# Image 0 of an attention kernel: combinations turned by DMA, heads 2 and 3 moved ahead, one load cut in two

## The chip, the core and the metric

The kernel runs on one core of a Trainium2 chip. The core has a matrix engine (TensorE, PE in the profile; its weight loads are listed apart as PEld), VectorE (DVE), ScalarE (ACT), GpSimd (POOL), and SyncE (SP), whose instruction queue issues all the DMAs here. The engines run side by side and wait for each other only through semaphores. The metric is the device time of one execution in microseconds (us).

## What is computed

Attention over eight images of 32 x 32 pixels with 256 channels and four heads, each head 256 wide, an output projection, and the input added back:

```python
xf = x.reshape(B, -1, C)                                  # 8 x 1024 x 256
qkv = jnp.einsum('bnc,cd->bnd', xf, W_qkv).reshape(B, -1, h, 3 * C)
q, k, v = jnp.split(qkv, 3, axis=-1)
atten = jax.nn.softmax(jnp.einsum('bihd,bjhd->bijh', q, k) * C ** (-0.5), axis=2)
res = jnp.einsum('bijh,bjhd->bihd', atten, v).reshape(B, -1, h * C)
res = jnp.einsum('bnd,dc->bnc', res, W_out) + b_out + xf
```

## The kernel before

**The algebra.** Keys and values are never formed. For each head, A = Wq Wk^T and M = Wv Wout are made once (a_product and m_product on PE). Scores of an image x are then (x A) x^T, and the result is the softmax weights times x, times M. Each 32-bit operand is split into a high and a low 16-bit half (ACT writes the high half, DVE the low one), and each product is three 16-bit matmuls: high*high, high*low, low*high. Products over 2 x 2 blocks are made with seven block products instead of eight. So an image is needed in four blocks as it stands and in four combinations of blocks, each turned (channels on the partitions), each in two halves; all of it lies in x_turn.

**The stages.** The program takes 32 pairs of image and head. Each has two halves of queries, each of those two units u. A unit is one row of seven score products, named "1", "2", "6", "5", "7", "4", "3" in the order of PE; ACT copies running sums out of PSUM (copy), DVE joins them with a running maximum (join), ACT makes two exponentials (exps: the high half, then the full one with its row sum), DVE subtracts (probs_part), and SP turns the probabilities by DMA (turn_tile) for PE to weigh with (weigh). In later pairs, weigh, the next queries and the output product stand between the score products and fill PE.

**The start, where the change is.** The order on each engine is written out by hand, and each engine works through its own list; a wait holds up all that stands behind it on that engine. SP: two halves of image 0 (L247), the four heads' query and key weights (load_head, L244), then four DMA transposes of image 0's plain halves (L255), each as soon as DVE has split that quarter; then wv, wo, bias and images 1 to 3 (L258 to L262). PE: 25 warming transposes (L533), then per head eight 128 x 128 transposes of weights (turn_weights, L386) and four fp32 matmuls (a_product, L395); turn_column (L419) turns a column of maxima for a scale. The four combinations of image 0 are summed by POOL into first_sums (L1476 to L1481), a view of the tile score, turned by PE in 16 transposes into banks 4 to 7 (first_block, L527), and split from PSUM by ACT (L849) and DVE (L1125) straight into x_turn. The first queries are q_bank (L447), q_copy (ACT L859), sums and low halves (DVE first_queries, L1132 to L1145). Only then do the first scores begin (L432). Heads 2 and 3, and the turned value weights (turn_v, L410), stand between and inside the products of the first unit. Their PSUM banks are emptied by ACT (keep L801, keep_a L806, keep_v L810).

**POOL** adds the bias to image 0 (L1529, four microseconds and a half) once bias has landed, and only behind that makes the sums for the second half's queries (q_sums, L1502 to L1513).

**The end.** After the last unit's exponentials, ACT copies the last weighted sums (y_part, L886), DVE makes their low half (L1182), and PE goes on with the output products (last_out, L491).

## Time and profile before

| | us |
|---|---|
| median of three runs | 1605.93 |
| the three runs | 1605.93, 1603.2, 1605.96 |
| the profiled execution | 1603.29 |
| its span in the trace | 1601.5 |
| PE busy | 1589.5 (99%) |
| DVE busy | 1266.3 (79%) |
| ACT busy | 1083.1 (68%) |
| POOL busy | 506.0 (32%) |
| granted TensorE clock | 1.0 |

The profiled execution took 1.8 us more than its span, for what lies around the program, and is near the fastest of the three runs; the other two lie 2.7 us above it. PE is busy in nearly all of the span, so what matters is where PE still waits and what it is given to do. PE's list of waits has little between 23 and 60 us: 1.1 us for DVE's low halves of queries, 0.3 for ACT, 0.2 for DVE's split weights.

### The profile page before, as it was taken

To read this page: it belongs to the slowest core of one execution; us is meant where nothing else is said; L and a number is where in the kernel's file an instruction comes from. 1 tells how busy PE (TensorE), PEld (TensorE's weight loads), DVE (VectorE), ACT (ScalarE), POOL (GpSimd) and SP (SyncE) were. 2 spreads that over 40 slices of the span, in tenths; PEclk is the share of its full clock that TensorE was granted. 3 is DMA by queue.
4 is the path that set the end of the run, shared out by engine and by line. 5 is a ranking of instruction groups with operands and counts; after the bars stand their busy time and mean duration, and the time that the engine had idled before them with its cause. 6 is when DMAs were issued, how large, how long until landed. Compare 5 with 4: busy or idle time off the path is not lost. (4 is left out here: it accounts for less than half of the span.)

```text
span 1601.5 us, 33913 instructions
## 1 busy us (share of the span) xinstructions
PE 1589.5 (99%) x8802; PEld 867.9 (54%) x8802; DVE 1266.3 (79%) x2647; ACT 1083.1 (68%) x1630; POOL 506.0 (32%) x592
## 2 busy tenths in 40 slices
PE   8999999999999999999999999999999999999999
PEld 6455555555555555555555555555555555555556
DVE  6889987878778877778878788787787787777774
ACT  6767666666766766766666667667667667666663
POOL 4275321343322442323433223333223433201010
PEclk9999999999999999999999999999999999999999
DMA  9567755565455564465545655555555554554544
GB/s 253 92 125 140 143 94 99 101 128 118 87 107 120 98 131 85 96 127 105 118 89 98 128 120 101 101 97 111 105 98 98 102 115 92 101 93 82 112 90 88
DMA packets 628275, 175.74 MB, mean 110 GB/s; under 512 B 604560, under 2 KB 627216, under 8 KB 628240
## 3 DMA queue, kind: packets, MB, share of 16 engines
q1 hardware_dynamic: 628240, 175.32, 55.1%
q8 instruction: 17, 0.28, 0.1%
q14 instruction: 18, 0.15, 0.0%
HBM read 16.91 MB, written 8.39 MB: 16 GB/s over the span
## 5 line engine op out<-in xcount | busy, mean ns | idle before, releaser
L520 PE MATMUL ps<-probs_t,x_nat 128*128 128x512 f16 x3024 | 723.3, 379 | 0.0
L432 PE MATMUL ps<-x_turn,q_t 128*128 (+1 forms) x2688 | 643.6, 379 | 2.1 <-DVE q_t L1132 1.1
L1188 DVE TENSOR_TENSOR wqk<-score,wqk 128x1024 f16<-128x1024 f32 x256 | 362.0, 1417 | 141.4 <-ACT score L904 141.1
L520 PEld LDWEIGHTS ps<-probs_t,x_nat 128*128 (+1 forms) x3024 | 295.8, 98 | 318.5
L432 PEld LDWEIGHTS ps<-x_turn,q_t 128*128 128x128 f16 x2688 | 261.7, 98 | 282.3 <-issue 2.5
L900 ACT ACTIVATE wqk<-score,exp_bias,exp_scale 128x1024 f16<-128x1024 f32 x256 | 316.5, 1236 | 132.3 <-DVE exp_bias L1250 132.2
L894 ACT ACTIVATE wqk<-ps 128x512 f32<-128x512 f32 x384 | 225.4, 587 | 244.5 <-PE ps L432 240.0
L904 ACT ACTIVATE score<-score,exp_bias,exp_scale 128x1024 f32<-128x1024 f32 x256 | 314.5, 1229 | 0.0
L1502 POOL TENSOR_TENSOR q_s<-q_s 128x256 f32<-128x256 f32 x63 | 46.6, 740 | 792.8 <-DVE q_s L1164 748.9
L1222 DVE CUSTOM_DVE_ANT_0 score<-wqk,ps 128x512 f32<-128x512 f32 x256 | 175.8, 687 | 112.4 <-ACT wqk L894 67.4
L1222 DVE CUSTOM_DVE_ANT_0 score<-wqk,ps,row_max 128x512 f32<-128x512 f32 x256 | 190.4, 744 | 22.7 <-DVE row_max L1222 20.3
L482 PE MATMUL ps<-wo,y_t 128*128 (+1 forms) x1488 | 182.7, 273 | 0.0
L482 PEld LDWEIGHTS ps<-wo,y_t 128*128 128x128 f16 x1488 | 145.6, 98 | 43.3
L1175 DVE TENSOR_TENSOR q_t<-q_s,q_t 128x768 f16<-128x768 f32 x126 | 147.0, 1167 | 1.4 <-POOL q_t L1513 1.4
L881 ACT ACTIVATE q_s<-ps 128x256 f32<-128x256 f32 x177 | 66.7, 377 | 74.2 <-PE ps L469 74.2
L870 ACT ACTIVATE q_t<-q_s 128x768 f16<-128x768 f32 x118 | 111.2, 942 | 0.0
L1209 DVE SCALAR_TENSOR_TENSOR x_res<-ps,row_fac,x_res 128x256 f32 (+1 forms) x248 | 102.8, 477 | 7.7 <-issue 5.0
L469 PE MATMUL ps<-x_turn,a_c 128*128 (+1 forms) x708 | 106.2, 273 | 1.5 <-DVE q_s L1164 1.5
L1164 DVE SCALAR_TENSOR_TENSOR q_s<-ps,q_s 128x256 f32<-128x256 f32 x236 | 99.4, 421 | 2.0
L886 ACT ACTIVATE y_t<-ps 128x512 f16<-128x512 f32 x126 | 73.8, 585 | 36.0 <-PE ps L520 35.9
L469 PEld LDWEIGHTS ps<-x_turn,a_c 128*128 (+1 forms) x708 | 69.1, 98 | 47.8 <-DVE q_s L1164 2.5
L1505 POOL TENSOR_TENSOR q_s<-q_s 128x256 f32<-128x256 f32 x63 | 46.2, 733 | 149.6 <-DVE q_s L1164 149.6
(137 smaller groups left out, 1038.7 us busy)
## 6 DMA issues: line engine op xcount, KB each, us to landing
probs_t<-wqk SPq DMA_TRANSPOSE x512, 3.1
x_res<-in_x_dram SPq DMA_DIRECT2D x7, 1024.0 KB, 5.6
out_dram<-x_res SPq DMA_DIRECT2D x7, 1024.0 KB, 4.6
wv<-in_x_dram SPq DMA_DIRECT2D x4, 1024.0 KB, 5.9
wqk<-in_L_conv_W_qkv_dram SPq DMA_DIRECT2D x4, 512.0 KB, 7.8
x_res<-in_x_dram SPq DMA_DIRECT2D x2, 512.0 KB, 4.0
wv<-in_L_conv_W_qkv_dram SPq DMA_DIRECT2D x2, 512.0 KB, 5.3
wo<-in_L_conv_W_out_dram SPq DMA_DIRECT2D x1, 1024.0 KB, 7.9
```

What stands on the lines that cost most here:

```text
L432: mm = pe.matmul(ps[:, bank, :], q_t[:, half, l, left, u * P:(u + 1) * P], x_blocks(k, g, r, n, c), start=(begin and (l, r) == (0, 0)), st ...
L469: mm = pe.matmul(ps[:, Q_BANK + bank, o * 2 * P:(o + 1) * 2 * P], left[0][:, bass.ds(head + (l * ASIZE + left[1] * P), P)], rhs, start=(na ...
L482: mm = pe.matmul(ps[:, Q_BANK + pair, i * C:(i + 1) * C], y_t[:, l, c, q0:q0 + P], m_w[:, bass.ds(head + (r * ASIZE + c * C), C)], start=f ...
L520: mm = pe.matmul(ps[:, Y_BANK + c, :], lhs, probs_t[:, half_of, r, j, :], start=(j == 0 and (l, r) == (0, 0)), stop=(j == JT - 1 and (l, r ...
L870: act.activation(q_t[:, par, 0, first:end].rearrange("p b q -> p (b q)"), q_s[:, first + 1:end + 1, :].rearrange("p b q -> p (b q)"), ACT. ...
L894: act.activation(part[:, slot, :], ps[:, U_BANK, :], ACT.Copy).then_inc(copied, 1)
L900: act.activation(probs_n[:, row, 0, :], score[:, row, :], ACT.Exp, bias=exp_bias[:, row:row + 1], scale=exp_scale[:, half:half + 1]).then_ ...
L904: act.activation(score[:, row, :], score[:, row, :], ACT.Exp, bias=exp_bias[:, row:row + 1], scale=exp_scale[:, half:half + 1], accum_out= ...
L1175: dve.tensor_tensor(q_t[:, par, 1, first:end].rearrange("p b q -> p (b q)"), q_s[:, first + 1:end + 1, :].rearrange("p b q -> p (b q)"), q ...
L1188: dve.tensor_tensor(probs_n[:, row, 1, :], score[:, row, :], probs_n[:, row, 0, :], ALU.subtract).then_inc(probs_split, 1)
L1209: dve.scalar_tensor_tensor(out=dst, in0=ps[:, Q_BANK + pair_, i * C:(i + 1) * C], scalar=row_fac[:, half, q:q + 1], in1=dst, op0=ALU.mult, ...
L1222: dve.tensor_tensor_reduce(score[:, row, keys * BANK:(keys + 1) * BANK], part[:, slot, :], ps[:, bank, :], 1.0, start, ALU.add, ALU.max, r ...
```

## The change

Six edits, all in the first 40 us and the last 25:

1. Head 0's query weights are a transfer of their own ahead of the image; its key weights follow the image (new semaphore w0_keys_in).
2. POOL's combine waits for DVE's first spread.
3. first_sums are split as they stand, by ACT and DVE, into sums_nat, a free part of probs_t; four DMA transposes on SP, behind wv and ahead of wo, turn them into x_turn (fs_turned). PE's 16 transposes are gone. The wait for all four transposes stands before score product "6" of the first unit.
4. PE makes A of heads 1 and 2 and turns head 3's weights before the first scores; head 3's a_product stands between "2" and "6" of the first unit, and turn_v of heads 0 and 1 between "5" and "7". The banks change with it. a_product of head 0 now comes ahead of head 1's weight transposes.
5. ACT's list follows: all four first tiles ahead of keep(2); keep(4) and keep(5) still ahead of q_copy, and behind first_sums_part; keep(6) and keep(7) between the two high halves of the first queries.
6. At the end y_part of c = 0 stands between the last exponentials on ACT, and between the last two probs_part on DVE.

```diff
@@ SP
+            sp.dma_start(wqk[:, :, 0, 0:C], wsrc[:, :, 0, 0:C]).then_inc(w_in[0], 16)
             for n in range(2):
                 sp.dma_start(x_res[:, 4 * n:4 * n + 4, :], x_dram[0][:, 4 * n:4 * n + 4, :]).then_inc(x0_in[n], 16)
-            load_head(0)
+            sp.dma_start(wqk[:, :, 0, C:2 * C], wsrc[:, :, 0, C:2 * C]).then_inc(w0_keys_in, 16)
...
             for s in range(CT):
                 sp.dma_start(wv[:, s], wsrc[:, s, :, 2 * C:3 * C]).then_inc(wv_in, 16)
+            for i in range(4):
+                sp.wait_ge(fs_split, i + 1)
+                sp.sem_inc(sp_begun, 1)
+                dst = x_turn[:, 2:4, :, :, i * P:(i + 1) * P].rearrange("p l n c q -> p (l n c) q")
+                sp.dma_start_transpose(dst, sums_nat[:, i].rearrange("p l b q -> p (l b q)")).then_inc(fs_turned, 16)
@@ PE, ahead of the first scores
             turn_weights(4, 0, 0)
             turn_column(0, 6)
+            pe.wait_ge(w0_keys_in, 16)
             turn_weights(5, 0, 1)
+            pe.wait_ge(w_kept_act, 2)
+            a_product(0, 0)
...
-            pe.wait_ge(w_kept_act, 2)
-            a_product(0, 0)
+            pe.wait_ge(w_in[2], 16)
+            turn_weights(4, 2, 0)
+            turn_column(1, 7)
+            turn_weights(5, 2, 1)
             pe.wait_ge(w_kept_act, 4)
-            half_product(3, 1, 0)
-            turn_column(1, 7)
-            half_product(3, 1, 1).then_inc(a_made, 1)
-
-            pe.wait_ge(first_summed, 4)
-            pe.wait_ge(a_scale_ready, 1)
-            for b in range(4):
-                first_block(b)
-            pe.wait_ge(w_in[2], 16)
-            turn_weights(1, 2, 0)
-            turn_weights(2, 2, 1)
+            a_product(3, 1)
...
             pe.wait_ge(w_kept_act, 6)
-            a_product(1, 2)
+            pe.wait_ge(w_in[3], 16)
+            turn_weights(4, 3, 0)
+            turn_weights(5, 3, 1)
+            pe.wait_ge(column_read, 2)
+            a_product(6, 2)
@@ PE, first unit: behind "2", ahead of "6", behind "5"
-                    pe.wait_ge(xt_split, 4)
-                    pe.wait_ge(w_in[3], 16)
-                    turn_weights(4, 3, 0)
-                    turn_weights(5, 3, 1)
-                    pe.wait_ge(wv_in, 16 * CT)
-                    turn_v(6, 0)
-                    turn_v(7, 1)
+                    pe.wait_ge(w_kept_act, 8)
+                    a_product(7, 3)
...
+                if first:
+                    pe.wait_ge(fs_turned, 64)
                 score_product(k, half, u, "6", U_BANK, S2, (1, 0, 1), False)
...
-                    pe.wait_ge(w_kept_act, 8)
-                    a_product(4, 3)
+                    pe.wait_ge(wv_in, 16 * CT)
+                    turn_v(4, 0)
+                    turn_v(5, 1)
@@ ACT
+            def first_sums_part(i):
+                act.activation(sums_nat[:, i, 0].rearrange("p b q -> p (b q)"),
+                               first_sums[:, i].rearrange("p b q -> p (b q)"), ACT.Copy,
+                               scale=col(XF0 + 3)).then_inc(fs_high, 1)
@@ DVE
+            def first_sums_part(i):
+                dve.wait_ge(fs_high, i + 1)
+                hi, lo = (sums_nat[:, i, l].rearrange("p b q -> p (b q)") for l in range(2))
+                dve.scalar_tensor_tensor(out=lo, in0=first_sums[:, i].rearrange("p b q -> p (b q)"),
+                                         scalar=col(XF0 + 3), in1=hi, op0=ALU.mult,
+                                         op1=ALU.subtract).then_inc(fs_split, 1)
@@ DVE and ACT, the end
             probs_part(2 * f - 1, 0)
+            y_part(f - 2, 0)
             probs_part(2 * f - 1, 1)
-            for c in range(CT):
-                y_part(f - 2, c)
+            y_part(f - 2, 1)
@@ POOL
+            pool.wait_ge(spread_ready, 1)
             combine([first_sums[:, :, b, :] for b in range(4)],
```

What stands on PE from head 0's product to product "3" of the first unit, before. ident,score are the combinations, x_turn,a_w the first queries, x_turn,q_t scores, probs_t a weight product, wv the value weights:

```order
L395 MATMUL ps<-probs_t 128x256 x6
L419 MATMUL ps<-ident,spread 128x128
L395 MATMUL ps<-probs_t 128x256 x2
L527 MATMUL ps<-ident,score 128x128 x16
L386 MATMUL ps<-ident,wqk 128x128 x8
L447 MATMUL ps<-x_turn,a_w 128x512 x12
L395 MATMUL ps<-probs_t 128x256 x4
L432 MATMUL ps<-x_turn,q_t 128x512 x6
L386 MATMUL ps<-ident,wqk 128x128 x8
L410 MATMUL ps<-ident,wv 128x128 x8
L432 MATMUL ps<-x_turn,q_t 128x512 x6
L395 MATMUL ps<-probs_t 128x256 x4
```

And in the changed kernel, over the same stretch:

```order
L406 MATMUL ps<-probs_t 128x256 x4
L397 MATMUL ps<-ident,wqk 128x128 x12
L427 MATMUL ps<-ident,spread 128x128
L397 MATMUL ps<-ident,wqk 128x128 x4
L406 MATMUL ps<-probs_t 128x256 x4
L455 MATMUL ps<-x_turn,a_w 128x512 x12
L397 MATMUL ps<-ident,wqk 128x128 x8
L406 MATMUL ps<-probs_t 128x256 x4
L440 MATMUL ps<-x_turn,q_t 128x512 x6
L406 MATMUL ps<-probs_t 128x256 x4
L440 MATMUL ps<-x_turn,q_t 128x512 x6
L418 MATMUL ps<-ident,wv 128x128 x8
```

The 16 transposes of combinations are gone; head 3's weight transposes moved from between the first score products to the place ahead of them.

SP's queue from the first transposes on, before:

```order
L255 DMA_TRANSPOSE x_turn<-x_nat 128x8x128 x4
L258 DMA wv<-in_L_conv_W_qkv_dram 128x4x256 x2
L259 DMA wo<-in_L_conv_W_out_dram 128x8x256
L260 DMA bias<-in_L_conv_b_out_dram 128x256
L262 DMA x_res<-in_x_dram 128x8x256 x3
```

And in the changed kernel:

```order
L260 DMA_TRANSPOSE x_turn<-x_nat 128x8x128 x4
L263 DMA wv<-in_L_conv_W_qkv_dram 128x4x256 x2
L269 DMA_TRANSPOSE x_turn<-probs_t 128x8x128 x4
L270 DMA wo<-in_L_conv_W_out_dram 128x8x256
L271 DMA bias<-in_L_conv_b_out_dram 128x256
L273 DMA x_res<-in_x_dram 128x8x256 x3
```

Four transposes entered between the value weights and the output weights.

ACT from head 1's weights to the first high half of queries, in the changed kernel (probs_t<-score,cols is first_sums_part, probs_t<-ps keep):

```order
L803 ACTIVATE probs_t<-ps 128x512 x2
L921 ACTIVATE x_nat<-ps 128x512
L851 ACTIVATE probs_t<-score,cols 128x512
L835 ACTIVATE a_w<-ps,cols 128x512
L808 ACTIVATE a_spare<-ps 128x512
L851 ACTIVATE probs_t<-score,cols 128x512 x3
L803 ACTIVATE probs_t<-ps 128x512 x2
L862 ACTIVATE q_s<-ps 128x512 x2
L934 ACTIVATE q_t<-q_s 128x768
```

One part of the combinations moved ahead of a_w; the count of instructions ahead of q_s is as before.

## Rows read from the trace of the kernel before

**Rows 1.** The page's busy line: us, share of the span, instructions.
```profile
PE 1589.5 (99%) x8802; PEld 867.9 (54%) x8802; DVE 1266.3 (79%) x2647; ACT 1083.1 (68%) x1630; POOL 506.0 (32%) x592
```

**Rows 2.** Timeline, PE before the first scores: start, us, engine, line, operation, count, idle.
```profile
8.44 0.65 PE L386 MATMUL ps<-ident,wqk 128*128 128x128 f32 x4 [1.83 <-DMA wqk<-in_L_conv_W_qkv_dram]
...
15.31 1.94 PE L527 MATMUL ps<-ident,score 128*128 128x128 f32 x16 [0.37 <-DVE cols L1058]
...
17.96 2.75 PE L447 MATMUL ps<-x_turn,a_w 128*128 128x512 f16 x12
```

**Rows 3.** Timeline, PE in the first unit.
```profile
23.36 1.46 PE L432 MATMUL ps<-x_turn,q_t 128*128 128x512 f16 x6 [0.92 <-DVE q_t L1132]
24.65 1.04 PE L386 MATMUL ps<-ident,wqk 128*128 128x128 f32 x8
25.52 1.04 PE L410 MATMUL ps<-ident,wv 128*128 128x128 f32 x8
26.75 1.46 PE L432 MATMUL ps<-x_turn,q_t 128*128 128x512 f16 x6 [0.19 <-DVE q_t L1132]
28.04 1.89 PE L395 MATMUL ps<-probs_t 128*128 128x256 f32 x8
29.77 1.46 PE L432 MATMUL ps<-x_turn,q_t 128*128 128x512 f16 x6
31.06 2.75 PE L447 MATMUL ps<-x_turn,a_w 128*128 128x512 f16 x12
33.65 2.10 PE L432 MATMUL ps<-x_turn,q_t 128*128 128x512 f16 x9
```

**Rows 4.** Timeline, DVE and ACT on the way to the first queries.
```profile
7.22 1.25 DVE L1048 TENSOR_SCALAR spread<-ones,cols 128x128 f32<-128x128 f32 x1
...
15.92 0.75 DVE L1097 SCALAR_TENSOR_TENSOR a_w<-ps,cols,a_w 128x512 f16<-128x512 f32 x1
...
18.54 1.12 ACT L801 ACTIVATE probs_t<-ps 128x512 f32<-128x512 f32 x2
...
20.75 0.60 ACT L859 ACTIVATE q_s<-ps 128x512 f32<-128x512 f32 x1 [0.61 <-PE ps L447]
```

**Rows 5.** Timeline, SP's queue at the value weights and the bias.
```profile
18.85 1.66 SPq L258 DMA_DIRECT2D wv<-in_L_conv_W_qkv_dram  x2
...
21.22 1.52 SPq L260 DMA_DIRECT2D bias<-in_L_conv_b_out_dram  x1
```

**Rows 6.** The view of line L255: issue ns (min/median/max), starts, and landing.
```profile
L255 SPq DMA_TRANSPOSE x_turn<-x_nat x4: 1232/1281/1346, 11.9 to 17.5; - x4
...
DMA to landing us min/median/max: 3.2/3.7/4.7
```

**Rows 7.** The view of line L276, its one transpose from 34 to 36 us.
```profile
L276 SPq DMA_TRANSPOSE probs_t<-wqk x1: 1272/1272/1272, 34.9 to 34.9; - x1
...
DMA to landing us min/median/max: 4.3/4.3/4.3
```

**Rows 8.** By stretch: the last two figures are DMA share and GB/s.
```profile
13.00:16.00 3.00, 2.63 (x16) 1.84 (x15) 2.41 (x9) 2.19 (x5) 1.38 (x3) 1.00 0.91 174
20.00:24.00 4.00, 3.08 (x15) 1.94 (x14) 3.19 (x7) 2.18 (x4) 0.77 (x2) 1.00 1.01 265
```

**Rows 9.** Timeline, POOL at the bias and behind it.
```profile
28.89 4.52 POOL L1529 TENSOR_TENSOR x_res<-x_res,bias 128x2048 f32<-128x2048 f32 x1 [3.37 <-DMA bias<-in_L_conv_b_out_dram]
...
37.55 0.73 POOL L1502 TENSOR_TENSOR q_s<-q_s 128x256 f32<-128x256 f32 x1 [4.13 <-ACT q_s L859]
```

**Rows 10.** Timeline, the end: last exponential, y_part, last_out.
```profile
1578.96 1.23 ACT L904 ACTIVATE score<-score,exp_bias,exp_scale 128x1024 f32<-128x1024 f32 x1
...
1581.74 0.60 ACT L886 ACTIVATE y_t<-ps 128x512 f16<-128x512 f32 x1 [0.98 <-PE ps L520]
...
1582.29 1.47 PE L491 MATMUL ps<-wo,y_t 128*128 128x256 f16 x12 [0.58 <-DVE y_t L1182]
```

**Rows 11.** The view of line L533, the warming transposes: ns min/median/max.
```profile
L533 PE MATMUL ps<-ident x25: 272/418/473, 1.7 to 6.3; 128*128 128x128 f32 x25
```

More of the change, by code:

```diff
@@ L963, in unit @@
                     exps(n - 1, 1 - half if u == 0 else half, 1 - u, 1,
[L964 removed]
+                         (lambda: copy(n, "u2", "6", 1, "12")) if early else None)
                 if u == 0 and sevens:
@@ L1433, in _ @@
             probs_part(2 * f - 1, 0)
+            y_part(f - 2, 0)
             probs_part(2 * f - 1, 1)
-            for c in range(CT):
-                y_part(f - 2, c)
+            y_part(f - 2, 1)
             row_inverses(f - 1, 1)
```

64 lines of the change are left out of this document (24 added, 40 removed).

## The prediction, made before the changed kernel was run

> **What bounds the kernel now.** I read the page's busy line first: PE is busy 1589.5 of 1601.5 us [rows 1]. Between the start and the last few microseconds the time is PE's list and little else, so a change can gain only by taking work off PE, or by closing one of its few waits, and it can lose by opening a new one. Every edit here lies in the first 40 us or at the very end, so the steady stretch between is the same program moved as a whole. Next I read the timeline of PE at the start, from product to product. Before the first scores it works nearly without a pause from 8.44 us on: it waits 1.83 us for head 0's weights and 0.37 for a scale, then turns the combinations and queries follow at 17.96 [rows 2]. In the first unit it waits 0.92 us and 0.19 us for DVE's low halves of queries, then it is full to product "3" at 33.65 [rows 3]. That moment, 33.65, is the one I move: all later score products follow it at PE's own pace. Last I read SP's queue and the DMA views, because one piece of work goes over to them [rows 5 to 8].
>
> **The change, part by part.** *The transposes taken off PE.* From the start of the 16 transposes to the start of what stands behind (head 2's eight weight transposes, 0.87 us as in [rows 3], which run up to the queries at 17.96 [rows 2]) is 17.96 - 0.87 - 15.31 = 1.78 us. Of the 2.65 us not all was in the way: DVE had head 0's A split at 15.92 + 0.75 = 16.67 [rows 4], so the first queries can start 17.96 - 16.7 = 1.3 us earlier at most if A's chain stays where it is.
>
> *The first transfer, POOL's wait, A's chain.* Head 0's query weights come ahead of the image, so the image lands later by the time of 256 KB, up to 1.0 us at 265 GB/s [rows 8]. Against that stands DVE's spread: 1.25 us here [rows 4], beside POOL's combine, for an operation over 128 x 128. With POOL held until it is over, I take the operation to be short, up to 1 us less. The two cancel. The price is that POOL's four sums now start only when that spread is over, so DVE's next spread may fall beside the last of them and pay what the first one saved. So A's chain ends between 1 us earlier and 1 us later; I take 0.2 earlier.
>
> *ACT ahead of the first queries.* ACT has the same number of 512-wide operations ahead of q_copy as before, in another order. The one that empties head 1's product can't run before that product is made, at about 16.2 us: PE was done with it at 15.31 - 0.37 = 14.94 [rows 2], and now has head 2's weights ahead of it, 0.87, and up to 0.4 us of waiting for DVE's column. Behind it stand its own copy, three parts of the combinations, two keeps (1.12 us [rows 4]) and two copies, each of 512 columns and 0.6 us [rows 4]: 0.6 + 1.8 + 1.1 + 1.2 = 4.7, so the copies end at 20.9 instead of 20.75 + 0.60 = 21.35 [rows 4]. PE's gain of 1.3 us shrinks to 0.4 here. The first scores then start at about 22.95 instead of 23.36 [rows 3], and product "6" could start at 26.35 instead of 26.75, since its operand comes down the same chain of ACT and DVE.
>
> *The transposes given to SP.* This is the new wait. They stand behind wv. wv is issued at 18.85 and takes 1.66 us to issue [rows 5]; at best all that is 0.25 us earlier, since DVE splits the last tile behind A as before. So the first of the four is issued at 20.3. Each takes 1.28 us to issue [rows 6], hence the fourth begins at 20.3 + 3 x 1.28 = 24.15. What ACT and DVE do for them is no obstacle: DVE's four parts, 0.75 us each like the split of A [rows 4], can follow that split, at 16.67, and are over by about 20.7 even with a microsecond of small operations between. From the issue to the landing is 3.2 us at the least [rows 6]: 27.35. That is the lower bound. The upper one follows from the bytes. wv is 1.05 MB, and from 20 to 24 us the DMA engines moved 4 x 265 GB/s = 1.06 MB [rows 8], at a share of 1.01: full. In 13 to 16 us two transposes took a share of 0.91 of 3 us, 1.36 us of all engines for each [rows 8]. If the queue is worked off in order, the four run from 23.75 (24.0 less the 0.25) for 4 x 1.36 = 5.45, to 29.2, and land 3.2 - 1.28 - 1.36 = 0.6 later: 29.8. Which of the two? The nearest row is the one transpose issued at 34.9, while images 1 to 3 were still being moved: it landed after 4.3 us, not 3.2 [rows 7], so it stood behind them. I take 29.8, and keep 27.35 and, with the slowest landing of line L255, 4.7 for 3.2 [rows 6], 31.3 as ends.
>
> The trace agrees with a rule of the Trainium skill ("DMA: Bandwidth & Descriptors", Queues, rings and completion order): each DMA engine takes the descriptors of one issuer's ring in their order. By that rule the four would land at 29.8; if transposes could pass a copy on the ring, at 27.35.
>
> *The first unit from "6" on.* In front of "6" nothing else stands that could be late. Behind it PE has "6" and "5" (28.04 - 26.75 = 1.29), the value weights (25.52 - 24.65 = 0.87, for eight transposes), "7" and "4" (31.06 - 29.77 = 1.29), and the next queries (33.65 - 31.06 = 2.59) [rows 3]: 6.04 us. Before it was 6.90, with head 3's product (29.77 - 28.04 = 1.73) where the value weights now stand. Product "3" comes at 29.8 + 6.04 = 35.85, **2.2 us later** than 33.65; with the bounds, between 0.25 earlier and 3.7 later. The work that was put ahead of "6" to fill PE (head 3's product) ends at about 26.0, so PE stands idle for some 3.8 us: it lost 1.78 us of transposes and gained a wait of twice that.
>
> *What is queued behind.* wo, bias and images 1 to 3 go out behind the four, 5 us later on SP. Bias was issued at 21.22 and POOL waited for it until 28.89 [rows 5, 9]. Now it follows the transposes' data at 29.2, behind 1.05 MB of wo (2.9 us) and itself, so it lands at about 33.6, and POOL's addition of 4.52 us ends at 38.1. POOL's next sums were at 37.55, started by ACT's copies [rows 9]; they move with the 2.2 us to 39.75. So 1.6 us of cover is left, and this costs nothing as long as "6" is late as well. The images end their transfer up to 5.45 us later, and the probabilities' transposes of the first unit queue behind them: the first landed at 34.9 + 4.3 = 39.2 [rows 7]. Their buffer is written again only by the next unit's exponentials, and those move by the 2.2 us too. I cost this at 0 and name it below.
>
> *The end.* ACT's last exponential runs from 1578.96, and the second y_part follows PE at 1581.74; PE's last_out waited 0.58 us for DVE's low half, until 1582.29 [rows 10]. The first y_part now lies ahead of that exponential, and its low half ahead of the last probs_part, which it delays by about 0.7 us; but the transposes of that part are needed only some 8 us later. PE goes on at once: -0.58, I take **-0.55**, bounds -0.6 and 0.
>
> **The sum.** +2.2 - 0.55 = +1.7 us (from -0.8 to +3.7). On the profiled execution, 1603.29, that is 1605.0. Its span is 1601.5, and the 1.8 us around it stay. That execution is near the fastest of the three runs, whose mean is 1605.0 and median 1605.93; a fresh median may fall anywhere among them, so I put the change on the mean: **1606.7**.
>
> **The rivals.** *The transposes are hidden.* The four land at 27.35, or the chain of the first queries decides at 26.35. For it speaks that wv's own data may be done earlier than the sum of bytes says, since wo, issued next, may have bytes in those four microseconds as well; against it the row at 34.9. "3" then comes 0.25 to 1.25 us earlier; with the end, -0.8 to -1.8: 1604.2 to 1603.2.
>
> *PE loses its clock.* The granted clock is 1.00 in the stretches read [rows 8]. But the warming transposes have a median of 418 ns and a minimum of 272 [rows 11], the same form later 273: after the idle time ahead of the program PE ran more slowly, for at least 13 of the 25 transposes, which start within 1.7 to 6.3 us, so for some 2.5 to 4.2 us. The wait of 1.83 us left it at speed [rows 2]. Here the wait is 3.8 us. If it is long enough, the next 2.5 to 4.2 us of work run at about half speed and cost 1.3 to 2.1 us more: +1.7 + 2.1 = +3.8, 1608.8, **slower** by over 0.2%. It decides only if the four land near 29.8 or later. The Trainium skill states it as a rule ("TensorE: Matmul & The Clock Gate", HAM oscillation): waits for DMA that are long enough put the clock back from 2.4 to 1.2 GHz. This trace shows no such wait inside the program; by the rule the time would be 1608.8.
>
> *Bias is late while "6" is not.* If the transposes land early but wo and bias don't, POOL ends at 38.1 against 37.3: +0.8 on the hidden case, 1605.
>
> **How the numbers follow.** The forecast, "6" held to 29 to 31 us at full clock: 0.52. Hidden: 0.27. The clock: 0.12. Bias: 0.04. Something else: 0.05. A measurement of this kernel can tell about 0.2%, 3.2 us. The forecast and the hidden case lie within it save for their ends; the clock case lies beyond it in most of its part. So faster 0.04, same 0.83, slower 0.13. The range goes from the hidden case on a low run, 1602.3, to the clock case, 1609.3.
>
> **What would show it.** In the new trace: a wait of PE ahead of "6" of about 3.8 us put down to a DMA into x_turn (the main step; under 1.5 us, it was hidden); "3" at 35.85; the new transposes' median landing at 4.5 us or more; q_copy ending near 20.9; eight transposes of wv after the wait at 272 ns each (at 418, the clock fell); POOL's bias addition starting near 33.6; the end's 0.58 us gone. The prediction is wrong if the four land before 27 us or after 32, or if images 1 to 3, pushed back by 4 us, make ACT or PE wait for the first turned probabilities.

## The result, and the profile after

The changed kernel took 1610.32 us (median of 6, 1608.11 to 1611.96), the kernel before 1603.9 us (median of 6, 1602.81 to 1605.96, the three of the table above among them). The ratio is 1.0038, with a 95% interval of 1.0028 to 1.0049: slower by 0.4%, some 6 us. The profiled execution took 1609.65 us, its span is 1607.8, 6.3 longer than before, and its mean granted clock is 0.996, where it was 1.0. In all comparisons of this document the executions of the kernel before fall into two groups, 1602.8 to 1604.1 us at a mean granted clock of 1.0 and 1604.5 to 1606.6 us at 0.999 or 0.998.

The page's busy line hardly differs from [rows 1]:

```profile
PE 1591.7 (99%) x8786; PEld 868.1 (54%) x8786; DVE 1267.9 (79%) x2647; ACT 1083.2 (67%) x1630; POOL 506.7 (32%) x592
```

PE has 16 instructions fewer and 2.2 us more busy time. The timeline of PE up to product "3", in the columns of [rows 2, 3], shows both losses:

```profile
6.50 0.60 PE L397 MATMUL ps<-ident,wqk 128*128 128x128 f32 x4
10.32 0.47 PE L427 MATMUL ps<-ident,spread 128*128 128x128 f32 x1 [3.22 <-DVE spread L1050]
...
12.34 3.78 PE L406 MATMUL ps<-probs_t 128*128 128x256 f32 x8 [0.69 <-ACT probs_t L803]
...
20.34 2.76 PE L455 MATMUL ps<-x_turn,a_w 128*128 128x512 f16 x12 [0.49 <-DVE a_w L1099]
...
26.27 1.46 PE L440 MATMUL ps<-x_turn,q_t 128*128 128x512 f16 x6
27.57 1.89 PE L406 MATMUL ps<-probs_t 128*128 128x256 f32 x8
32.94 2.50 PE L440 MATMUL ps<-x_turn,q_t 128*128 128x512 f16 x6 [3.49 <-DMA x_turn<-probs_t]
35.23 1.72 PE L418 MATMUL ps<-ident,wv 128*128 128x128 f32 x8
36.79 1.46 PE L440 MATMUL ps<-x_turn,q_t 128*128 128x512 f16 x6
38.08 2.75 PE L455 MATMUL ps<-x_turn,a_w 128*128 128x512 f16 x12
40.67 2.11 PE L440 MATMUL ps<-x_turn,q_t 128*128 128x512 f16 x9
```

Each start against [rows 2, 3]: the first queries at 20.34 for 17.96 (+2.4), the first scores at 26.27 for 23.36 (+2.9), "6" at 32.94 for 26.75 (+6.2), "3" at 40.67 for 33.65 (+7.0). There are two waits, of 3.22 us ahead of the first column and of 3.49 us ahead of "6". What follows each of them is slow: the eight matmuls of head 0's product take 3.78 us, where eight of the same form take 1.89 us at 27.57; "6" with "5" behind it takes 2.50 us for 1.46, and the eight transposes of wv 1.72 us for 1.04. By stretch (columns as in [rows 8]: PE, PEld, DVE, ACT, POOL, then granted clock, DMA share, GB/s) the clock says why:

```profile
5.00:10.00 5.00, 2.10 (x15) 1.86 (x13) 2.61 (x4) 0.60 (x1) 0.00 (x0) 0.93 1.04 370
10.00:15.00 5.00, 3.99 (x11) 3.12 (x12) 3.25 (x8) 3.04 (x5) 4.47 (x4) 0.50 0.24 91
...
32.00:36.00 4.00, 3.06 (x10) 1.68 (x11) 0.00 (x0) 0.60 (x1) 0.00 (x0) 0.65 0.89 268
36.00:40.00 4.00, 4.00 (x21) 2.25 (x20) 1.41 (x5) 1.57 (x3) 2.30 (x1) 0.92 1.02 318
```

A granted clock of 0.50 is the level of 1.2 GHz for 2.4. PE was at it through 10 to 15 us, and again for a part of 32 to 40 us. The first fall came while PE stood idle for the column (0.83 in 8 to 10 us), the second within half a microsecond of the end of the wait ahead of "6" (1.00 up to 33 us, 0.61 in 33 to 34).

The timeline of DVE and POOL shows where the first wait comes from. Before, the two reads of the image (half_max) began at 4.41 and 5.78 us, and the spread ran from 7.22 to 8.47 [rows 4]:

```profile
5.89 1.22 DVE L1080 TENSOR_REDUCE half_max<-x_res 128x1 f32<-128x1024 f32 x1 [5.89 <-DMA x_res<-in_x_dram]
8.54 1.22 DVE L1080 TENSOR_REDUCE half_max<-x_res 128x1 f32<-128x1024 f32 x1 [1.42 <-DMA x_res<-in_x_dram]
...
9.98 0.29 DVE L1050 TENSOR_SCALAR spread<-ones,cols 128x128 f32<-128x128 f32 x1
...
12.93 3.45 DVE L1122 SCALAR_TENSOR_TENSOR x_nat<-x_res,cols,x_nat 128x512 f16<-128x512 f32 x2 [1.04 <-ACT x_nat L846]
14.24 1.60 POOL L1484 TENSOR_TENSOR score<-x_res,score 128x512 f32<-128x512 f32 x1
...
41.36 0.95 DVE L1050 TENSOR_SCALAR spread<-ones,cols 128x128 f32<-128x128 f32 x1
```

The image is read 1.5 and 2.8 us later. The spread is as short as hoped, 0.29 us for 1.25, but it begins 2.76 us later. DVE's low halves of the first two tiles take 3.45 us; in the kernel before the same pair took 1.42, with POOL's sums already over. SP's queue, and the view of line L269 (the four new transposes), with the time from issue to landing:

```profile
14.81 7.45 SPq L260 DMA_TRANSPOSE x_turn<-x_nat  x4
22.32 1.34 SPq L263 DMA_DIRECT2D wv<-in_L_conv_W_qkv_dram  x2
23.78 7.16 SPq L269 DMA_TRANSPOSE x_turn<-probs_t  x4
30.99 0.58 SPq L270 DMA_DIRECT2D wo<-in_L_conv_W_out_dram  x1
31.62 0.61 SPq L271 DMA_DIRECT2D bias<-in_L_conv_b_out_dram  x1
```

```profile
L269 SPq DMA_TRANSPOSE x_turn<-probs_t x4: 1245/1602/2382, 23.8 to 29.7; - x4
...
DMA to landing us min/median/max: 3.1/3.8/5.5
```

Against [rows 5] wv is issued 3.5 us later. The four take 7.16 us to issue, not 4 x 1.28 = 5.1. The last one, issued at 29.7, needs 3.1 us, and "6" follows at 32.94. POOL gets the bias late as well, 37.70 for 28.89 [rows 9]:

```profile
37.70 4.53 POOL L1534 TENSOR_TENSOR x_res<-x_res,bias 128x2048 f32<-128x2048 f32 x1 [6.52 <-DMA bias<-in_L_conv_b_out_dram]
```

From "3" to the last 30 us PE's list stays 7.0 to 7.1 us behind that of the kernel before. The end gives some back. PE's last long weighing and what follows it, before:

```profile
1576.36 5.34 PE L520 MATMUL ps<-probs_t,x_nat 128*128 128x512 f16 x24
```

and in the changed kernel:

```profile
1583.48 5.34 PE L528 MATMUL ps<-probs_t,x_nat 128*128 128x512 f16 x24
1588.66 1.47 PE L499 MATMUL ps<-wo,y_t 128*128 128x256 f16 x12
```

Before, 5.93 us lay between the two starts (1582.29 in [rows 10]), with DVE's low half as the wait; now 5.18: -0.75 us. +7.0 - 0.75 is the 6.3 us of the span.

### The profile page after: what moved, and what is told of

It is laid out like the page before. It is cut to its first block, busy times and chain, and to the rows that moved or that the text cites. A ratio compares the mean times of both kernels' runs of the same rounds, so it can differ in the third digit from the quotient of the medians.

```text
span 1607.8 us, 33889 instructions
## 1 busy us (share of the span) xinstructions
PE 1591.7 (99%) x8786; PEld 868.1 (54%) x8786; DVE 1267.9 (79%) x2647; ACT 1083.2 (67%) x1630; POOL 506.7 (32%) x592
## 3 DMA queue, kind: packets, MB, share of 16 engines
HBM read 16.91 MB, written 8.39 MB: 16 GB/s over the span
## 4 chain that ended last, share of the span: by engine, by line
PE 86%; DVE 0%; issue 0%; DVEq 0%; ACT 0%
PE ps L528 36%; PE ps L440 32%; PE ps L490 9%; PE ps L477 8%; PE ps L510 1%; PE ps L499 0%; DVE q_t L1178 0%; DVE x_res L1212 0%; DVE score L1225 0%; DVEq L69 0%; DVE y_t L1456 0%; ACT y_t L1033 0%; DVE score_scale L1065 0%; DVE exp_bias L1253 0%; DVE x_power L1065 0%
## 5 line engine op out<-in xcount | busy, mean ns | idle before, releaser
L1225 DVE CUSTOM_DVE_ANT_0 score<-wqk,ps,row_max 128x512 f32<-128x512 f32 x256 | 190.5, 744 | 22.7 <-DVE row_max L1225 20.3
```

Of the source, the lines that this page charges most:

```text
L1225: dve.tensor_tensor_reduce(score[:, row, keys * BANK:(keys + 1) * BANK], part[:, slot, :], ps[:, bank, :], 1.0, start, ALU.add, ALU.max, r ...
```

## The experiments

The theory after the result: four things cost time. **(1)** The query weights ahead of the image make it late. **(2)** The four transposes stand behind wv on SP's queue. **(3)** Bias comes so late that POOL's addition meets DVE. **(4)** POOL, held for the spread, adds beside DVE's first tiles. The end edit alone gains. The rival: it is the clock. PE waits somewhere, falls to 1.2 GHz, and the rest is a consequence; then idle matmuls in the waits would repair it, whatever the order of the queue. A ratio is to the kernel before, on the same chip, with its 95% interval. Kernels 1 to 4 ran on one chip, 5 to 8 on a second and 9 to 12 on a third; the kernel before has medians of 1603.35, 1603.3 and 1603.45 us there. Edits 4 and 5 (the order of the heads on PE and ACT) were not undone by themselves in any run.

| kernel | median us (lowest to highest) | ratio | granted clock |
|---|---|---|---|
| changed | 1610.32 (1608.11 to 1611.96) | 1.0038 (1.0028 to 1.0049) | 0.996 to 0.998 |
| 1 weights whole again | 1607.93 (1606.92 to 1609.28) | 1.0024 (1.0014 to 1.0034) | 0.996 to 0.999 |
| 2 transfer edit alone, on before | 1606.89 (1604.26 to 1608.21) | 1.0021 (1.0011 to 1.0031) | 0.998 to 1.0 |
| 3 changed, 58 idle transposes | 1610.88 (1610.36 to 1611.13) | 1.0043 (1.0026 to 1.0059) | 1.0 |
| 4 = 1, wv ahead of the turned image | 1604.06 (1603.17 to 1606.72) | 1.0002 (0.9992 to 1.0012) | 0.997 to 1.0 |
| 5 = 4, bias behind wv | 1603.33 (1601.97 to 1604.90) | 0.9996 (0.9987 to 1.0006) | 0.998 to 1.0 |
| 6 = 3, bias behind wv | 1610.17 (1609.21 to 1611.09) | 1.0037 (1.0024 to 1.0050) | 0.999 to 1.0 |
| 7 end edit alone, on before | 1602.75 (1602.05 to 1606.11) | 0.9997 (0.9988 to 1.0006) | 0.998 to 1.0 |
| 8 = 5, POOL free, 39 warming | 1601.85 (1601.26 to 1603.14) | 0.9986 (0.9977 to 0.9995) | 1.0 |
| 9 = 8, POOL held | 1603.18 (1602.36 to 1603.42) | 0.9995 (0.9986 to 1.0005) | 1.0 |
| 10 = 1, 39 warming | 1608.03 (1607.25 to 1609.26) | 1.0024 (1.0013 to 1.0035) | 0.998 to 0.999 |
| 11 = 3, 36 idle transposes for 58 | 1610.32 (1608.61 to 1611.11) | 1.0037 (1.0024 to 1.0051) | 0.998 to 1.0 |
| 12 = 7, 39 warming | 1602.57 (1601.94 to 1603.98) | 0.9992 (0.9983 to 1.0001) | 1.0 |

**1. The weights whole again.** The first edit undone, all else as changed.

```diff
-            sp.dma_start(wqk[:, :, 0, 0:C], wsrc[:, :, 0, 0:C]).then_inc(w_in[0], 16)
             for n in range(2):
                 sp.dma_start(x_res[:, 4 * n:4 * n + 4, :], ...).then_inc(x0_in[n], 16)
-            sp.dma_start(wqk[:, :, 0, C:2 * C], wsrc[:, :, 0, C:2 * C]).then_inc(w0_keys_in, 16)
+            load_head(0)
...
-            pe.wait_ge(w0_keys_in, 16)
```

> The changed kernel with head 0's weights whole again and behind the image; all else as changed. Theory 1 (three things add up: the extra transfer makes the image late; the four transposes behind wv hold product 6; and each of the two long waits of PE that follow lets its clock fall): the image's second half is read at about 5.8 us instead of 8.5, the clock holds through the first 20 us, the first queries start near 16.7 instead of 20.3, product 6 is held by the transposes until about 29.7, the clock falls there once, product 3 near 37.5 instead of 40.7, span about 1604.7. Theory 2 (the image's delay is a matter of the new order and of POOL beside DVE, not of the transfer): the first queries still start after 19 us and the span stays above 1606.5.

1607.93 for 1610.32: the transfer edit is 2.4 us of the loss by the medians (the two profiled executions differ by 1.0), the larger part is elsewhere. The image is read at 4.46 us again, as theory 1 has it. But the first queries start at 19.39 and the span is 1606.8, the numbers that theory 2 of the expectation named: undoing the edit doesn't bring the early start back. The clock falls here too, after a wait of only 1.88 us ahead of the first weights (granted clock 0.80 in 8 to 10 us, 0.50 in 10 to 16), and again after the wait ahead of "6", which is as long as it was:

```profile
32.03 1.70 PE L438 MATMUL ps<-x_turn,q_t 128*128 128x512 f16 x6 [3.52 <-DMA x_turn<-probs_t]
```

**2. The transfer edit alone, on the kernel before.**

```diff
+            sp.dma_start(wqk[:, :, 0, 0:C], wsrc[:, :, 0, 0:C]).then_inc(w_in[0], 16)
...
-            load_head(0)
+            sp.dma_start(wqk[:, :, 0, C:2 * C], wsrc[:, :, 0, C:2 * C]).then_inc(w0_keys_in, 16)
```

> The kernel before with head 0's weights in two transfers, the first ahead of the image, and nothing else of the change. Theory 1: the image's second half is read at about 8.5 us instead of 5.8, PE waits over 3 us for the first column of maxima, the clock falls, and everything from the first queries on is 2.5 to 4.5 us later; span 1604 to 1606. Theory 2: the transfer of 256 KB costs its own time only, up to 1 us; span 1601.5 to 1602.5.

Slower by 3.5 us in the median, from nothing but the cut and the order of the first transfers. The profiled execution is its fastest, 1604.26 us at clock 1.0, and shows the part without the clock: the image is read at 5.39 and 7.29, PE waits 3.47 us for the first column, and "3" starts at 34.67, 1.0 later than in [rows 3]. That span, 1602.4, is what theory 2 named; the median is theory 1's:

```profile
10.03 0.33 PE L421 MATMUL ps<-ident,spread 128*128 128x128 f32 x1 [3.47 <-DVE spread L1051]
...
34.67 1.67 PE L434 MATMUL ps<-x_turn,q_t 128*128 128x512 f16 x7
```

The other nine, at 0.998 or 0.999, are 1.8 to 4.0 us above it. That they lose it to the clock behind this wait is argued from these figures; no trace of theirs shows it.

**3. The clock held up in the changed kernel.** Idle transposes in both waits, 28 behind the first query weights and 30 ahead of the wait for the fourth part.

```diff
             turn_weights(4, 0, 0)
+            for i in range(28):
+                pe.transpose(ps[:, 3, 0:P], ident[:], ident[:])
...
                 if first:
+                    for i in range(30):
+                        pe.transpose(ps[:, 4, 0:P], ident[:], ident[:])
                     pe.wait_ge(fs_turned, 64)
```

> The changed kernel with 28 idle transposes of the identity on PE behind head 0's query weights and 30 ahead of the wait for the four transposes; they compute nothing that is used. Theory 1: the granted clock stays at 1.0; head 0's product takes 1.9 us instead of 3.8, so the first queries start near 18.4 instead of 20.3; product 6 moves from 32.9 to about 31.0, and the six products and eight transposes behind it take 2.2 us instead of 3.9; product 3 near 37.1 instead of 40.7, span about 1604.3. Theory 2 (head 0's product is slow because of something beside it, not because of the clock): it still takes over 3 us, and the span stays at 1607 or more.

The clock is 1.0 in all four executions, and the time no better: 1610.88. So the rival falls as it was put: keeping the clock doesn't repair the change, and the span of 1604.3 us that I expected is missed by 4.6. The profile says where the gain goes. Head 0's product takes 1.99 us, for 3.78, but behind it PE now waits 1.36 us for DVE's second spread, and "6" still waits for its transposes (1.05 us, with 30 idle ones ahead). "3" starts at 38.77, 1.9 earlier than in the changed kernel; then PE waits 1.79 us for DVE's third spread, which takes 3.06 us beside POOL's bias addition (37.91 + 4.52 = 42.43):

```profile
39.45 3.06 DVE L1054 TENSOR_SCALAR spread<-ones,cols 128x128 f32<-128x128 f32 x1
```

Behind that wait the two kernels are level (the next scores start at 43.67 and 43.60). The changed kernel waits a little more up to 52 us, which puts kernel 3 0.87 us ahead; it loses that again later, some 0.3 us bit by bit up to 1350 us, and 1.46 us near the end, for a transpose of probabilities that lands after 5.3 us (3.2 at most for the four of that stretch in the changed kernel):

```profile
1591.04 2.79 PE L510 MATMUL ps<-probs_t,x_nat 128*128 128x256 f16 x24 [1.46 <-DMA probs_t<-wqk]
```

**4. wv ahead of the turned image.** Kernel 1, with the value weights moved ahead of all transposes.

```diff
+            for s in range(CT):
+                sp.dma_start(wv[:, s], wsrc[:, s, :, 2 * C:3 * C]).then_inc(wv_in, 16)
             for i in range(4):
                 sp.wait_ge(xn_split, i + 1)
...
-            for s in range(CT):
-                sp.dma_start(wv[:, s], wsrc[:, s, :, 2 * C:3 * C]).then_inc(wv_in, 16)
             for i in range(4):
                 sp.wait_ge(fs_split, i + 1)
```

> As undo_load, with the two transfers of wv moved on SP ahead of the first transposes of the image, so that nothing stands between those and the four of the combinations. Theory 1 (what holds product 6 is the queue: wv's issue and bytes): the last of the four is issued by about 22.5 us and lands by 26, product 6 starts at 26.3 to 27, the clock stays at 1.0, product 3 near 32.5, span about 1600, faster than before by 1 to 2 us. Theory 3 (four transposes in a row are slow by themselves, or the split is late): product 6 starts after 28.5 and the span is above 1602.

1604.06 for 1607.93: the place on the queue, with the fall of the clock behind its wait, is 3.9 us, the largest single part. The span of 1600 that I expected is missed by 1.4. The four now go out 1.27 us apart and the last lands 27.1, where kernel 1 issued it at 28.7:

```profile
19.65 5.41 SPq L267 DMA_TRANSPOSE x_turn<-probs_t  x4
```

```profile
27.19 1.46 PE L438 MATMUL ps<-x_turn,q_t 128*128 128x512 f16 x6 [0.52 <-DMA x_turn<-probs_t]
...
33.24 2.11 PE L438 MATMUL ps<-x_turn,q_t 128*128 128x512 f16 x9
36.88 0.30 PE L425 MATMUL ps<-ident,spread 128*128 128x128 f32 x1 [1.53 <-DVE spread L1047]
```

"3" is at 33.24, 0.4 earlier than in [rows 3]. What the edit was for is there, and a new wait of 1.53 us takes it back: the third spread beside POOL's bias addition:

```profile
32.13 4.53 POOL L1531 TENSOR_TENSOR x_res<-x_res,bias 128x2048 f32<-128x2048 f32 x1 [3.74 <-DMA bias<-in_L_conv_b_out_dram]
...
33.93 2.81 DVE L1047 TENSOR_SCALAR spread<-ones,cols 128x128 f32<-128x128 f32 x1
```

**5. Bias behind wv**, on kernel 4.

```diff
+            sp.dma_start(bias[:], ...).then_inc(bias_in, 16)
             for i in range(4):
                 sp.wait_ge(xn_split, i + 1)
...
-            sp.dma_start(bias[:], ...).then_inc(bias_in, 16)
             for b in range(1, SLOTS):
```

> As undo_load_wv, with the bias also loaded behind wv, ahead of all transposes. In undo_load_wv product 3 stands 0.4 us ahead of before, yet the span is the same; PE waits 1.5 us there for DVE's spread at 34 to 37 us, which takes 2.8 us instead of 0.3 while POOL adds the bias (32.1 to 36.7). Theory 4 (POOL's bias addition, late because its load is late, holds DVE's spread and POOL's own sums): POOL adds the bias from about 28 to 32.7, the spread takes 0.3 us, the wait goes, span about 1600.0 instead of 1601.4. Theory 5 (the spread is slow for another reason): the span stays at 1601.2 or more.

POOL adds bias from 28.36 to 32.88, the third spread takes 0.29 us, and the wait of PE is gone. The profiled execution, at clock 1.0 as kernel 4's, is 1602.11 for 1603.17 us: -1.06. The medians differ by 0.7. This is theory (3), confirmed for a kernel in which "6" is early.

```profile
28.36 4.52 POOL L1531 TENSOR_TENSOR x_res<-x_res,bias 128x2048 f32<-128x2048 f32 x1
```

```profile
33.84 0.29 DVE L1047 TENSOR_SCALAR spread<-ones,cols 128x128 f32<-128x128 f32 x1
```

**6. Bias early in kernel 3.** The same edit there, with bias between wv and the four.

> As warm (the changed kernel with idle transposes in both long waits), with the bias loaded behind wv, ahead of the four transposes. warm came to a span of 1608.9 although its product 3 stood at 38.8 and not at 40.7, since PE then waited 1.8 us for the spread, which ran into POOL's bias addition. Theory 4: without that, what is left is product 3 at about 38.8 to 39, 5.1 us behind before, less 0.7 at the end: span about 1606, so the clock's price in the changed kernel was real and was paid again elsewhere. Theory 5: the span stays above 1608.

1610.17 for 1610.88, and a span of 1608.4: theory 4, which had 1606, is missed. The wait behind "3" goes (the spread takes 0.29 us), but "6" comes 0.6 later than in kernel 3, "3" is at 39.39, and PE waits again near the end, 1.33 us.

**7. The end edit alone, on the kernel before.**

```diff
             probs_part(2 * f - 1, 0)
+            y_part(f - 2, 0)
             probs_part(2 * f - 1, 1)
-            for c in range(CT):
-                y_part(f - 2, c)
+            y_part(f - 2, 1)
```

> The kernel before with the last edit alone: the first y_part between the last exponentials on ACT and between the last two probs_part on DVE. Theory 1: PE's wait of 0.58 us ahead of the last output products goes, the stretch from the last 24 weighing matmuls to the first output product takes 5.2 us instead of 5.9, span 0.6 to 0.8 shorter (1600.8 where the clock holds). Rival: the last turned probabilities come 0.7 us later and PE waits for them instead; no gain.

The profiled span is 1600.7 for 1601.5: -0.8, the wait of 0.58 us is gone and last_out starts at 1581.53 for 1582.29. Of ten executions the six at clock 1.0 are 1602.05 to 1602.78, where before had 1602.8 to 1604.1. The interval of the ratio includes 1.0: so small a gain shows in the trace, not in the median.

**8. The parts together**: kernel 5, POOL not held, 39 warming transposes for 25.

```diff
-            for i in range(25):
+            for i in range(39):
...
-            pool.wait_ge(spread_ready, 1)
             combine([first_sums[:, :, b, :] for b in range(4)],
```

> The changed kernel with the loads in the order of before, wv and bias loaded ahead of all transposes, POOL's combine not held, and 39 warming transposes instead of 25. If the theories so far hold: first tiles on DVE are not slowed by POOL (0.8 us each, not 1.8), PE's second turn_column comes near 13.7 instead of 14.6, the first queries near 16.7, the four transposes land by 26, the clock holds in every run; product 3 near 32.0, span about 1599, faster than before by 2 to 3 us. If holding POOL was a gain: span at or above that of wv_bias.

1601.85 us, ratio 0.9986 (0.9977 to 0.9995), all eleven executions at 1.0: the only version that is faster than before by more than its interval. The gain is 1.5 us by the medians and 2.2 by the ratio, where I expected 2 to 3; the span that I expected, 1599, is 1601.3 in the profiled execution, its slowest. It keeps the new transposes and the end edit, and drops the first two edits.

**9. POOL held again**, in kernel 8: the difference of the two is that one wait.

> The fastest version so far (head 0's weights whole, both value weights and the bias ahead of the turned image, 39 warming transposes, POOL not held) with the one difference that POOL waits for the spread of the image's maxima, as in the changed kernel. If holding POOL costs, because its additions then run beside DVE's first tiles (1.75 us each in the changed kernel, 1.42 for two where it was not held), it reads 0.3 to 1.5 us above 1601.85: 1602.2 to 1603.3. If it does not matter once the value weights are early: 1601.6 to 1602.1. All executions at clock 1.000 by either.

1603.18 for 1601.85, both at clock 1.0: 1.3 us by the medians. The two kernels ran on different chips and the intervals of their ratios overlap, but nine of the eleven executions of kernel 8 lie below the lowest of kernel 9. The profiles show what is exchanged. Held:

```profile
7.33 0.29 DVE L1047 TENSOR_SCALAR spread<-ones,cols 128x128 f32<-128x128 f32 x1
...
11.51 2.44 DVE L1119 SCALAR_TENSOR_TENSOR x_nat<-x_res,cols,x_nat 128x512 f16<-128x512 f32 x2 [0.79 <-ACT x_nat L843]
11.61 1.79 POOL L1481 TENSOR_TENSOR score<-x_res,score 128x512 f32<-128x512 f32 x1
```

Not held:

```profile
7.31 1.26 DVE L1047 TENSOR_SCALAR spread<-ones,cols 128x128 f32<-128x128 f32 x1
...
12.26 1.42 DVE L1119 SCALAR_TENSOR_TENSOR x_nat<-x_res,cols,x_nat 128x512 f16<-128x512 f32 x2 [0.79 <-ACT x_nat L843]
```

1.02 us are lost at the first tiles, beside POOL's last sum; not held, that sum is over at 11.06, before the first tile. At the spread 0.97 us are gained, but nothing waits for them: the spread is ready at 7.62 and 8.57, and PE begins head 0's weights, which stand ahead of the column, only at 8.86 and 9.62. The start of those weights varies about as much (8.86 and 9.62 here, 8.35 in kernel 5), so the two traces show the exchange, but not the 1.3 us of the medians.

The size is less sure than the sign. Kernel 5 is held too, has 25 warming transposes and ran on the chip of kernel 8: its five executions at clock 1.0 have a median of 1602.11, 0.26 above kernel 8. Kernel 12 against the six of kernel 7 at clock 1.0 puts the price of 39 transposes for 25 at 0.15 us. By that route holding POOL costs 0.4 us, by kernels 8 and 9 it costs 1.3.

**10. Kernel 1 with 39 warming transposes**, to take the first fall of the clock away and leave the second.

> The changed kernel with head 0's weights whole behind the image, and 39 warming transposes. That kernel with 25 gave 1607.93 us at clocks of 0.996 to 0.999, with two falls of the clock: one before the first product (L404 x8 in 3.78 us), one behind "6" (2.10 us for 1.04). Theory (the first fall is PE's idle time ahead of the first column, the second PE's wait for the fourth transpose, and the order of the queue sets most of the rest): the first fall goes, the second stays, "6" still waits 2 to 4 us for the DMA, 1606.0 to 1607.5 us, clock 0.998 to 0.999. Rival (the first fall sets everything behind it, the queue only follows): 1604.5 or less.

Forecast 1606.0 to 1607.5; it reads 1608.03, the same as with 25 (1607.93). That doesn't price the first fall: most executions of kernel 1 read a mean clock of 0.998 or 0.999, as those of kernel 10 do, and only its profiled one and one more read 0.997 or less. The two profiled executions do: 1607.83 for 1608.65 us. The first fall is gone (1.00 from 4 to 16 us), the first scores start at 23.56 for 25.32, and then "6" waits 4.42 us for the DMA and starts only 0.9 earlier; behind it the clock is 0.60 in 32 to 36 us:

```profile
21.95 7.17 SPq L267 DMA_TRANSPOSE x_turn<-probs_t  x4
```

```profile
23.56 1.46 PE L438 MATMUL ps<-x_turn,q_t 128*128 128x512 f16 x6
...
31.16 2.14 PE L438 MATMUL ps<-x_turn,q_t 128*128 128x512 f16 x6 [4.42 <-DMA x_turn<-probs_t]
33.09 1.92 PE L416 MATMUL ps<-ident,wv 128*128 128x128 f32 x8
```

So the wait for the queue stays when the first fall goes, and it brings the second fall with it. This is also the cleanest pair with kernel 4, whose first scores start at 23.48: "6" at 31.16 against 27.19 is 4.0 us of queue, and from "6" to "3" 7.72 against 6.05 us is 1.7 us of clock.

**11. 36 idle transposes for 58** (28 and 8).

> The changed kernel with 28 idle transposes behind the first query weight and 8 (not 30) ahead of the wait for the fourth part. With 30 it gave 1610.88 at clock 1.0: the stage behind "3" ran 0.85 us earlier than in the changed kernel, but 22 us before the end TensorE waited 1.46 us for a transpose that took 5.3 us to land and 3.1 to 3.6 elsewhere, and 0.4 us went between 75 and 1350 us. If the 58 added instructions make that late landing (where they shift the instruction stream against the last transposes), 36 need not: 1609.0 to 1609.9 us, the last wait gone. If they do not: 1610.5 to 1611.2 and the wait is there. The clock falls at "6" if 8 are too few to bridge it: then up to 1 us more.

Forecast 1609.0 to 1609.9 if the late landing goes: it is gone (PE goes on at 1590.83 without a wait), but the time is 1610.32. Eight transposes don't bridge the wait: PE waits 3.66 us ahead of "6" and the clock falls behind it, so what was won at the end was lost there. That the added instructions make the last landing late is neither shown nor excluded.

**12. The end edit with 39 warming transposes.**

> The kernel before with the end edit alone, and 39 instead of 25 warming transposes ahead of the first weights. The end edit alone gave 1602.05 to 1602.78 us in its executions at a mean granted clock of 1.0, and 1604.4 to 1606.1 in the others. Theory (the low executions differ only in that the clock falls once near the start, and 14 more warming transposes keep it up): every execution at 1.000, median 1602.0 to 1602.8 us, ratio 0.9985 to 0.9995. Rival (it falls for another reason than PE's idle time there): still two groups, median 1603 or more.

All eleven executions are at 1.0, as forecast, and none reads 1604.4 to 1606.1 any more, as four did in kernel 7. The median, 1602.57, is the one of kernel 7 less 0.2 and no better than that of kernel 7's six executions at clock 1.0 (1602.42), with single executions up to 1604.0: in the profiled one head 0's weights landed late, and PE began them at 9.33, for 7.77 in kernel 7.

## Why the prediction was wrong

It said 1606.7 us, 1.7 more than the 1605.0 it started from, within 1602.3 to 1609.3, and no measurable change with a chance of 0.83. The difference is 6.4. What failed is the stretch up to the first scores, where a delay was put at nothing, and the clock, which was left out of the sum. The miss of 4.6 us of span, by the prediction's own steps:

| step | predicted | measured | miss |
|---|---|---|---|
| first scores start | 22.95 | 26.27 | +3.3 |
| from there to "6" | 6.85 | 6.67 | -0.2 |
| from "6" to "3" | 6.05 | 7.73 | +1.7 |
| the end | -0.55 | -0.75 | -0.2 |

What the first row and the last waits consist of can be read off three profiled executions, each less one part. The first scores start at 26.27 in the changed kernel, at 25.32 without the transfer edit (kernel 1), and at 23.56 without the first fall of the clock as well (kernel 10), where 22.95 was forecast: 0.9 us for the late image, 1.8 for the clock, 0.6 for the rest. At "3" it is 40.67, 39.76, 38.88 and 35.85: 0.9, 0.9 and 3.0, and in the 3.0 are the 1.7 of the second fall and 1.4 of "6" later than forecast. Executions of one kernel differ by up to a microsecond here, so these parts are rough.

- **The first transfer: the step that failed first.** "Up to 1.0 us at 265 GB/s", cancelled by the quicker spread, so that A's chain would end 0.2 us earlier, at most 1 us later. Head 0's A was split at 20.29, 3.6 us later than in the kernel before (16.67 by [rows 4]). The image came 1.5 us (first half) and 2.8 us (second half) later; in kernel 2 it was 1.0 and 1.5, in kernel 6 1.3 and 2.2. A price from bytes and a rate gave the lower end of what occurs. The spread did shrink by 0.96 us, but it stood behind the second half. In the kernel before it was ready at 8.47, before PE reached the column at 8.93, so its length was not on the path there; with the weights ahead of the image it was. By kernels 1 and 2 the edit costs 2.4 and 3.5 us.
- **POOL held: the wrong sign.** I had the risk at the next spread. It costs 1.3 us by kernels 8 and 9 (0.4 by the other route), and the place that the traces show is DVE's first tiles, 3.45 us here for 1.42; I had not asked which DVE instructions POOL's sums are moved onto.
- **The transposes on SP: right in mechanism, and late by what stood ahead.** I took 20.3 for the issue of the first, 29.8 for the landing of the last and a wait of 3.8 us ahead of "6"; it was 23.78, 32.8 and 3.49. The median landing, though, is 3.8 us, not 4.5 or more: the delay shows as a long issue (up to 2.38 us for one), while the last lands 3.1 after its issue. The prediction saw this wait and costed it as the main loss; kernel 4 against 1 confirms it with 3.9 us, the clock's share included. The Trainium skill's rule ("DMA: Bandwidth & Descriptors", Queues, rings and completion order), that a DMA engine takes one issuer's descriptors in order, agrees with it: with wv ahead of the first transposes the four are no longer held.
- **The clock: a rival with too small a chance.** It had 0.12, for one place, and 1608.8, the nearest to what came. Both falls are in the trace. The second cost 1.7 us in the pair of kernels 4 and 10; I had said 1.3 to 2.1. The first, 1.89 us on one product, came down to 0.9 at "6" in the pair of kernels 1 and 10, since PE would have waited there for longer; in kernel 3 against the changed one it is 0.2. So the clock is the largest single part of the miss in the trace, and yet holding it up alone wins nothing (kernel 3). That the clock wasn't lost behind the 1.83 us of [rows 2] I took as a sign that short waits are safe. One execution was no proof: it was lost behind 1.88 us in kernel 1, and the kernel before has executions at 0.999 of its own. The rule of the Trainium skill ("TensorE: Matmul & The Clock Gate", HAM oscillation), that waits for DMA put the clock back, agrees with the second fall here, behind 3.49 us of waiting for the transposes; the first came in a wait of 3.22 us for DVE's spread, which itself waited for the image.
- **Bias.** POOL began its addition 4.1 us later than I had put it: 3.0 because the last transpose landed at 32.8 for 29.8, and 1.1 in what came behind it. My 2.9 us for wo stand in no row shown; at the 265 GB/s of [rows 8] its 1.05 MB take 4.0. I compared POOL's addition with POOL's next work alone, and missed that DVE's third spread lies beside it. In the changed kernel that costs nothing yet (0.95 us for 0.29, beside a full PE); PE waits 1.53 us for it as soon as "6" is early (kernel 4).
- **ACT and DVE ahead of the first queries.** q_copy ends at 24.27, 3.4 late. Most is inherited from the late image and the lost clock; 0.5 is its own, since from the first queries on PE to the first scores it is now 5.93 us (26.27 - 20.34), and was 5.40 [rows 2, 3].
- **The end.** Right: -0.55 forecast, -0.75 in the profile and in kernel 7.
- **The bounds.** My upper end for the landing, 31.3, counted slow queues but let everything ahead of them move by 1 us at most. Costs that follow one another in a chain (image late, so splits late, so transposes late, so clock lost) were bounded as if each could fail alone: the slow landing and the lost clock together give 1605.0 + 3.7 + 2.1 = 1610.8, above my upper end of 1609.3.

## What to carry to other kernels

Taking work off the busiest engine is worth what its list then stands still less, and a transfer that replaces it has to be placed by what is queued ahead of it: here the same four transposes cost 3.9 us with a megabyte of weights issued right ahead of them, and a wait of 0.5 us with those weights issued 17 us earlier. A clock held up by idle matmuls isn't time won while something else arrives late. When an operation of POOL is moved, look for the DVE instructions that it will now run beside, not for POOL's own next work. An edit ahead of the very first transfer that everything waits for deserves a run by itself before any other is put on top of it.

## What the runs showed of the hardware

- **A DVE instruction can be held until POOL's instruction ends, with no semaphore between them.** The engines were said above to wait for each other only through semaphores; these rows show another wait. The third spread, 0.29 us alone, took 0.95, 2.81 and 3.06 us when it started inside POOL's 128x2048 addition, and in all three cases ended 0.08 us behind it: 41.36 + 0.95 = 42.31 against 37.70 + 4.53 = 42.23 (changed), 33.93 + 2.81 = 36.74 against 36.66 (kernel 4), 42.51 against 42.43 (kernel 3). The first spread of the kernel before, 1.25 us, ended 0.08 us behind POOL's second sum (8.47 and 8.39). It is a wait for the whole instruction, not a slower pace. DVE's low halves show the same beside POOL's last sum: 16.38 against 15.84 (changed) and 13.95 against 13.40 (kernel 9), some 0.55 us behind both times. The Trainium skill describes this ("SBUF — State Buffer", SBUF: two separate sides): the port pair that DVE and GpSimd share is held for a full instruction, and the other one blocks. All of these cases agree.
- **A short wait can lose the clock, and not in each execution.** After 1.88 us of waiting the granted clock fell to 0.50 in kernel 1; after 1.83 us [rows 2], 3.47 us (kernel 2, profiled) and 1.71 us (kernel 8) it stayed at 1.00. In kernel 1 it fell after PE had gone back to work: the mean of 0.80 in 8 to 10 us puts the fall at 9.2, and the weights began at 8.49. With 39 warming transposes for 25 all 33 executions of kernels 8, 9 and 12 were at 1.0, while the seven of kernel 10 lost it behind a wait of 4.42 us ahead of "6".
- **A transfer of 256 KB ahead of the image delayed its second half by 1.5 to 2.8 us**, more than its bytes at the 370 GB/s moved in 5 to 10 us (0.7 us). Why is open.
- **One late landing at the end.** In kernels 3 and 6 a transpose of probabilities landed after 5.3 and 5.2 us, 20 us before the end, in the changed kernel after 3.2 at most, and kernel 11 had no such wait. Not settled.
